# Mixture-of-experts slots of 256 rows with w1 as the stationary operand

## The edit

Slots have 256 rows (two tiles of 128), and there are NS = 39 of them. The up product has w1 as the stationary operand (12 matmuls of 256 columns: four pieces of F, three products each), so its result is h already turned, and the four transposes of h are gone. b1 becomes a bias per partition, added by the Gelu activation (four of 256 columns a slot instead of one of 512). h is written to SBUF, from where its high part (ScalarE) and its low part (VectorE) are made, each in two pieces of 128x512 a slot. For slots 8 and later the expert's high and low w1 (4 KB a partition, 512 KB in all) are copied by a DMA from SBUF to one of two staging places in SBUF, once the up product of the slot two before is done. w1 is not centred any more; the second layer norm's shift is by the mean instead. The split of w1 and w2 is made up to two steps earlier. `x`, `out` and `ys` are laid out so that one partition holds neighbouring tokens, so DMAs move pieces of 1 KB and 2 KB. The padding at the start writes 256 rows for each expert in two DMAs instead of 128 in one. The result of a slot is scattered by two indirect DMAs.

```diff
     BG = G * P // S
     TB = S // P
-    REGION = T + P
+    R = 2
+    SLOT = R * P
+    REGION = T + SLOT
     ROW = D + 1
-    NS = K * NT + E - 1
+    NS = K * T // SLOT + E - 1
     ESH = (E - 1).bit_length()
     U = 8
     NR = (NS + 1) // U
-    V = 2 * U
+    V = 11
     NREST = NS - E
     SENT_OUT = K * T
+    AHEAD = 3
     EARLY = NG - 2
     SCATTERED = 16 * G * K
     assert D == P and (NS + 1) % U == 0 and U * ESH <= 24 and NG % 2 == 0 and NG >= 4 and E == NG and E == U
 
-    x_v = x.rearrange("b (u p) f -> p (b u) f", p=P)
-    out_v = out.rearrange("b (u p) f -> p (b u) f", p=P)
-    ys_v = ys.rearrange("(k t p) f -> p k t f", k=K, p=P)
+    x_v = x.rearrange("b (p u) f -> p b (u f)", p=P)
+    out_v = out.rearrange("b (p u) f -> p b (u f)", p=P)
+    ys_v = ys.rearrange("(b p u k) f -> p b (u k f)", p=P, u=TB, k=K)
...
-        more = qk[:].rearrange("p a g f -> p (a g f)")
-        xt = [ring[:, j * ROW:(j + 1) * ROW] for j in range(U)] + [more[:, j * ROW:(j + 1) * ROW] for j in range(U)]
-        xTh = sb("xTh", [P, 2, P], F32R)
-        xTl = sb("xTl", [P, 2, P], F32R)
-        h = ring[:, U * ROW:U * ROW + 2 * F].rearrange("p (b f) -> p b f", b=2)
-        hTh = sb("hTh", [P, 2, F], F32R)
-        hTl = sb("hTl", [P, 2, F], F32R)
-        yfrom = U * ROW + 2 * F
-        spent = sq[:].rearrange("p a d -> p (a d)")
-        y = ([ring[:, yfrom + j * D:yfrom + (j + 1) * D] for j in range(U)]
-             + [spent[:, j * D:(j + 1) * D] for j in range(U)])
-
-        R = 4
-        yback = w1s[:].rearrange("p e f -> p (e f)").rearrange("p (r k g d) -> p r k g d", r=R, k=K, g=G)
+        ring = spare[:, 1024:]
+        xt = [ring[:, j * R * ROW:(j + 1) * R * ROW].rearrange("p (a f) -> p a f", a=R) for j in range(V)]
+        xTh = sb("xTh", [P, 2, SLOT], F32R)
+        xTl = sb("xTl", [P, 2, SLOT], F32R)
+        hThl = sb("hThl", [P, 2, 2, FC, SLOT], F32R)
+        hTh, hTl = hThl[:, 0], hThl[:, 1]
+        hT = w1s[:].rearrange("p e f -> p (e f)")[:, 0:2 * FC * SLOT].rearrange("p (q c t) -> p q c t", q=2, c=FC)
+        stage = sb("stage", [P, 2, 2, F], F32R)
+        stage_v = stage[:].bitcast(F32)
+        w1hl_v = w1hl[:].bitcast(F32)
+        spent = [qk[:].rearrange("p a g f -> p (a g f)"), sq[:].rearrange("p a d -> p (a d)")]
+        y = [t[:, j * R * D:(j + 1) * R * D].rearrange("p (a d) -> p a d", a=R)
+             for t, k in zip(spent, (2 * U * P // (R * D), U * P // (R * D))) for j in range(k)]
+        assert len(y) >= V
+
+        B = 4
+        yback = w1s[:].rearrange("p e f -> p (e f)").rearrange("p (r g k d) -> p r g k d", r=B, k=K, g=G)
+        xin_v = xin[:].rearrange("p (b u) f -> p b (u f)", u=TB)
...
-        psXT = [psX[:, 0:P], psO[:, 512:512 + P]]
-        psH = [psQK[:, 0:F], psQK[:, 512:512 + F]]
-        psHT = [psQ, psKV]
-        psY = [psO[:, 0:2 * D], psG[:, 0:2 * D]]
+        psXT = [psX[:, 0:SLOT], psO[:, 512:512 + SLOT]]
+        psH = [[psQK[:, 0:512], psQK[:, 512:1024]], [psQ[:], psKV[:]]]
+        psY = [psO[:, 0:512], psG[:]]
...
             sp.wait_ge(s_go, 3)
             arrived = sp.value_load(go[0:1, 0:1], min_val=(NG // 2 - 1) * SCATTERED, max_val=NG // 2 * SCATTERED)
-            sp.wait_ge(s_w1, E)
+            sp.wait_ge(s_b1, 1)
             for p in range(2):
                 sp.wait_ge(s_scat[p], arrived)
 
             def load(s, r):
                 v = s % V
-                after(sp, s_back[v], 16 * (s // V))
-                sp.dma_start(xt[v], xs[bass.ds(r, P), :]).then_inc(s_xt[v], 16)
+                after(sp, s_back[v], 16 * R * (s // V))
+                sp.dma_start(xt[v], xs[bass.ds(r, SLOT), :].rearrange("(p a) f -> p a f", a=R)).then_inc(s_xt[v], 16)
 
             for s in range(E):
                 load(s, s * REGION)
 
-            sp.wait_ge(s_pad, 16 * 2)
+            sp.wait_ge(s_pad, 16 * 2 * R)
             sp.wait_ge(s_ptab, 1)
             for e in range(E):
-                r = sp.value_load(ptab[0:1, e:e + 1], min_val=0, max_val=E * REGION - P)
-                sp.dma_start(xs[bass.ds(r, P), :], xs[E * REGION:E * REGION + P, :]).then_inc(s_pad2, 16)
+                r = sp.value_load(ptab[0:1, e:e + 1], min_val=0, max_val=E * REGION - SLOT)
+                sp.dma_start(xs[bass.ds(r, SLOT), :], xs[E * REGION:E * REGION + SLOT, :]).then_inc(s_pad2, 16)
 
             def region_row(s):
                 return sp.value_load(rtab[0:1, s - E:s - E + 1], min_val=0, max_val=E * REGION)
 
+            def weights(s):
+                e = sp.value_load(etab[0:1, s - E:s - E + 1], min_val=0, max_val=E - 1)
+                sp.wait_ge(s_psH, 2 * (s - 1))
+                sp.dma_start(stage_v[:, s % 2:s % 2 + 1], w1hl_v[:, bass.ds(e, 1), :, :]).then_inc(s_stage[s % 2], 16)
+
             sp.wait_ge(s_tab, 1)
+            weights(E)
             first = [region_row(E + j) for j in range(2)]
             sp.wait_ge(s_pad2, 16 * E)
             for p in range(2):
                 sp.wait_ge(s_scat[p], NG // 2 * SCATTERED)
             for s in range(E, NS):
                 load(s, first[s - E] if s - E < len(first) else region_row(s))
+                if s - AHEAD > E:
+                    weights(s - AHEAD)
+            for s in range(NS - AHEAD, NS):
+                weights(s)
 
             for v in range(V):
-                sp.wait_ge(s_back[v], 16 * ((NS - 1 - v) // V + 1))
+                sp.wait_ge(s_back[v], 16 * R * ((NS - 1 - v) // V + 1))
             for c in range(NG):
-                if c >= R:
-                    sp.wait_ge(s_o, c - R + 1)
-                for k in range(K):
-                    sp.dma_start(yback[:, c % R, k], ys_v[:, k, c * G:(c + 1) * G, :]).then_inc(s_yb[c % R], 16)
+                if c >= B:
+                    sp.wait_ge(s_o, c - B + 1)
+                sp.dma_start(yback[:, c % B].rearrange("p (b u) k d -> p b (u k d)", u=TB),
+                             ys_v[:, c * BG:(c + 1) * BG]).then_inc(s_yb[c % B], 16)
             sp.wait_ge(s_out, 16 * NG)
...
             for s in range(NS):
                 v = s % V
                 pool.wait_ge(s_y, s + 1)
-                pool.indirect_dma_start(
-                    out=ys, out_offset=bass.IndirectOffsetOnAxis(ap=xt[v][:, D:ROW].bitcast(I32), axis=0),
-                    in_=y[v], in_offset=None,
-                    bounds_check=ys_bound, oob_is_err=False).then_inc(s_back[v], 16)
+                for a in range(R):
+                    pool.indirect_dma_start(
+                        out=ys, out_offset=bass.IndirectOffsetOnAxis(ap=xt[v][:, a, D:ROW].bitcast(I32), axis=0),
+                        in_=y[v][:, a, :], in_offset=None,
...
-            def centre_w1(e):
-                if 0 <= e < E:
-                    pe.wait_ge(s_wb, 32)
-                    after(pe, s_w1, e)
-                    centred(psQ[:], w1s[:, e, :], b1row[0:1, e, :]).then_inc(s_psW, 1)
+            def turn_b1():
+                pe.wait_ge(s_wb, 16 * 2)
+                pe.transpose(psQ[:, 0:E * FC], b1s[:], ident[0:E * FC, 0:E * FC]).then_inc(s_psW, 1)
...
             def turn_in(s):
                 q, v = s % 2, s % V
                 pe.wait_ge(s_xt[v], (s // V + 1) * 16)
                 after(pe, s_xTl, s - 1)
-                pe.transpose(psXT[q], xt[v][:, 0:D], ident[:]).then_inc(s_psXT, 1)
-
-            def up(s, e):
+                for a in range(R):
+                    mm = pe.transpose(psXT[q][:, a * P:(a + 1) * P], xt[v][:, a, 0:D], ident[:])
+                mm.then_inc(s_psXT, 1)
+
+            def up(s):
                 q = s % 2
                 if s < E:
                     pe.wait_ge(s_w1l, s + 1)
+                    w = w1hl[:, s]
+                else:
+                    pe.wait_ge(s_stage[q], 16 * ((s - E) // 2 + 1))
+                    w = stage[:, q]
                 pe.wait_ge(s_xTl, s + 1)
-                after(pe, s_h, s - 1)
-                pe.matmul(psH[q], xTh[:, q, :], w1h[:, bass.ds(e, 1), :], start=True, stop=False)
-                pe.matmul(psH[q], xTh[:, q, :], w1l[:, bass.ds(e, 1), :], start=False, stop=False)
-                pe.matmul(psH[q], xTl[:, q, :], w1h[:, bass.ds(e, 1), :], start=False, stop=True).then_inc(s_psH, 1)
-
-            def turn_h(s):
-                q = s % 2
-                pe.wait_ge(s_h, s + 1)
-                after(pe, s_hTl, s - 1)
+                after(pe, s_h, 2 * (s - 1))
                 for c in range(FC):
-                    mm = pe.transpose(psHT[q][:, c * P:(c + 1) * P], h[:, q, c * P:(c + 1) * P], ident[:])
-                mm.then_inc(s_psHT, 1)
+                    at, to = slice(c * P, (c + 1) * P), psH[q][c // 2][:, c % 2 * SLOT:(c % 2 + 1) * SLOT]
+                    pe.matmul(to, w[:, 0, at], xTh[:, q, :], start=True, stop=False)
+                    pe.matmul(to, w[:, 0, at], xTl[:, q, :], start=False, stop=False)
+                    mm = pe.matmul(to, w[:, 1, at], xTh[:, q, :], start=False, stop=True)
+                    if c % 2:
```

(191 more changed lines are left out.)

49 lines of the change are left out of this document (26 added, 23 removed).

## What the kernel has to compute

```python
# x (16, 256, 128); Wq Wk Wv Wo (128, 128); Wg (8, 128); w1 (8, 128, 512); b1 (8, 512); w2 (8, 512, 128); b2 (8, 128)
x = x + attention(layernorm(x))            # 16 heads of 8, no softmax over keys
z = layernorm(x)
probs = softmax(einsum("bsh,eh->bse", z, Wg))
topk_w, topk_idx = top_k(probs, 2)
h = einsum("bsh,ehf->bsef", z, w1) + b1
h = gelu(h, approximate=False)
eo = einsum("bsef,efh->bseh", h, w2) + b2
out = x + sum(topk_w[..., None] * eo[topk_idx], axis=2)
```

## Baseline

| what | value |
| --- | --- |
| median of three runs | 316.59 us (313.09 to 317.6) |
| the profiled execution's own time | 313.36 us |
| its span | 311.5 us |
| busy: PE, DVE, ACT, POOL | 79%, 67%, 55%, 47% |
| first row tile of a slot turned on TensorE | at 117.7 us |
| PE busy from 160 to 270 us (51 slots' result scatters in it) | 110.0 of 110.0 us, granted clock 1.00 |
| in that stretch: DVE, ACT, POOL busy | 66.2, 64.8, 49.5 us |
| last matmul ends | at 281.5 us |
| from there to the end of the span | 30.0 us |

### Profiler output for the unedited kernel

The page is one execution under the profiler, slowest core; times in us unless marked ns, Lnnn a source line. Parts: engine busy times, 40 slices in busy tenths (PEclk is TensorE's granted clock), DMA queues, the critical chain, the costliest instruction groups (busy, mean ns, idle before and its releaser), DMA issues.

```text
span 311.5 us, 6496 instructions
## 1 busy us (share of the span) xinstructions
PE 247.3 (79%) x1594; PEld 206.7 (66%) x1594; DVE 209.5 (67%) x790; ACT 171.1 (55%) x392; POOL 147.0 (47%) x175
## 2 busy tenths in 40 slices
PE   3848998897988557939999999999999999993000
PEld 1636775666755314939899999999999999982000
DVE  3468999999999584844756656566565565653584
ACT  4344478775846373524565655656556566562453
POOL 4354027777777777623343444444444544443000
PEclk9987999998999556998999999999999999998555
DMA  3999101111111115323322222121211211000996
GB/s 83 202 349 303 63 8 52 55 51 51 54 51 42 55 50 119 90 65 78 93 63 69 55 60 64 56 71 53 64 56 59 67 54 35 31 26 4 283 341 185
DMA packets 33787, 28.13 MB, mean 90 GB/s; under 512 B 4411, under 2 KB 28617, under 8 KB 33751
## 3 DMA queue, kind: packets, MB, share of 16 engines
q1 hardware_dynamic: 23880, 16.58, 20.1%
q0 software_dynamic: 4320, 8.43, 8.1%
q10 hardware_dynamic: 5552, 2.69, 3.2%
HBM read 16.58 MB, written 12.10 MB: 92 GB/s over the span
## 4 chain that ended last, share of the span: by engine, by line
PE 51%; DVE 28%; DMA 10%; SPq 4%; issue 3%; ACT 2%; POOL 0%; DVEq 0%; POOLq 0%; ACTq 0%
PE psQK L625 6%; PE psQK L626 5%; PE psG L648 5%; PE psQK L627 5%; PE psQ L634 5%; PE psO L648 5%; PE psKV L634 4%; PE psG L651 4%; PE psO L651 4%; DMA w1s<-ys 4%; DMA xin<-in_L_attn_x 3%; DVE n L899 3%; DVE qk L914 2%; DVE n L909 2%; DVE stats L857 2%
## 5 line engine op out<-in xcount | busy, mean ns | idle before, releaser
L463 POOL DMA_INDIRECT xs<-row,slot x64 | 64.4, 1007 | 37.1 <-issue 19.0
L472 POOL DMA_INDIRECT ys<-ring x39 | 37.8, 970 | 49.8 <-DVE ring L1116 47.7
L472 POOL DMA_INDIRECT ys<-sq,qk x32 | 31.0, 970 | 38.6 <-DVE sq L1116 38.6
L785 ACT ACTIVATE ring<-psQK 128x512 f32<-128x512 f32 x71 | 42.8, 603 | 2.0 <-PE psQK L627 2.0
L1104 DVE TENSOR_TENSOR hTl<-psKV,hTh 128x512 fp32r<-128x512 f32 x35 | 24.2, 692 | 29.3 <-ACT hTh L777 27.6
L1104 DVE TENSOR_TENSOR hTl<-psQ,hTh 128x512 fp32r<-128x512 f32 x36 | 24.9, 691 | 28.2 <-ACT hTh L777 28.2
L777 ACT CAST hTh<-psQ 128x512 fp32r<-128x512 f32 x36 | 21.1, 586 | 32.7 <-PE psQ L634 32.7
L777 ACT CAST hTh<-psKV 128x512 fp32r<-128x512 f32 x35 | 20.5, 586 | 31.9 <-PE psKV L634 27.8
L625 PE MATMUL psQK<-w1h,xTh 128*128 (+1 forms) x71 | 34.7, 489 | 1.0 <-DVE xTl L1099 0.7
L626 PE MATMUL psQK<-w1l,xTh 128*128 (+1 forms) x71 | 28.8, 406 | 0.0
L627 PE MATMUL psQK<-w1h,xTl 128*128 (+1 forms) x71 | 28.6, 403 | 0.0
(11 more groups left out here) (193 smaller groups left out, 582.4 us busy)
## 6 DMA issues: line engine op xcount, KB each, us to landing
w1s<-ys SPq DMA_DIRECT2D x16, 256.0 KB, 5.1
ring<-xs SPq DMA_DIRECT2D x39, 64.5 KB, 1.9
qk<-xs SPq DMA_DIRECT2D x32, 64.5 KB, 1.8
w1s<-in_L_ffn_w SPq DMA_DIRECT2D x1, 2048.0 KB
out<-x ACTq DMA_DIRECT2D x8, 256.0 KB, 5.1
xs<-row,slot POOLq DMA_INDIRECT x64, 2.3
ys<-ring POOLq DMA_INDIRECT x39, 2.3
xs<-padrow ACTq DMA_DIRECT2D x1, 516.0 KB, 6.5
```

What stands on the lines that cost most here:

```text
L463: pool.indirect_dma_start(out=xs, out_offset=bass.IndirectOffsetOnAxis(ap=slot[:, p, j, k:k + 1], axis=0), in_=row[:, p, j, k, :], in_offs ...
L472: pool.indirect_dma_start(out=ys, out_offset=bass.IndirectOffsetOnAxis(ap=xt[v][:, D:ROW].bitcast(I32), axis=0), in_=y[v], in_offset=None, ...
L785: act.activation(h[:, b % 2, :], psH[b % 2], ACT.Gelu).then_inc(s_h, 1)
```

## Timing with the edit

The kernel now needs 6.6% less time.

The changed kernel took 295.21 us (median; 291.35 to 296.65) where the kernel before took 315.24 us (312.95 to 318.5) beside it. The ratio is 0.934, 95% interval 0.929 to 0.939: faster by 6.6%. The profiled execution has a span of 294.0 us, against 311.5. The trace before is of one of that kernel's faster executions (313.36 us, where the median is 315.24) and the trace after of one of the slower ones (295.85 us), so the two traces lie 2.5 us closer together than the medians do.

A forecast was written before the change was run, and what follows sets the result against it. TensorE was taken to bound the slots, VectorE and the scatters the start. Start 113 us, slots 144 (140 plus 4 added) and end 30 gave a span of 287 and a time of 289 us, 279 to 302 in 8 cases of 10.

The forecast's parts named there:

- The step on what a slot costs: Slots of 256 rows: 3.4 us on TensorE and 3.4 us on ScalarE, taken together as a period of 3.6 us.
- the 140 us given to the slots: All 39 slots of 256 rows at the forecast period of 3.6 us, before the 4 us added.
- The step on the start: Before the slots: without w1's centring, scatters of group 5 end at 107.13 us, first turn at about 112 instead of 117.7.
- the 6 us that were booked: Gain expected at the start: first turn of rows at about 112 us instead of 117.7.
- The step on slot 8: Slot 8 waits: its load stands behind a copy that waits for slot 6's up product; part of 4 us added.
- the 4 us that it added: Added to the slots for the slow clock at first, the wait of slot 8 and the longer drain.
- The rival that did not come: Slots: w1 copies of 512 KB take 10 us, 31 slots 65 us more, about 350 us; called unlikely, slower 0.04.
- The end: After the last matmul: stays at 30 us, longer pieces helping reads of ys, two scatters for the last slot costing a little.

## Looking back

### Why the forecast was near, and which steps of it were wrong

**Main cause: TensorE bounds the slots, and the turning of h left it.** The kernel went from 315.2 to 295.2 us, and in the traces the slots went from 163.9 to 143.6 us. With w1 as the stationary operand the up product gives h already turned, so the four transposes of h in a slot are gone. A slot of 128 rows took 2.14 us of TensorE, 0.44 of it for four transposes; a slot of 256 rows takes 3.46 us. By these, 71 x 2.14 = 152 us became 39 x 3.46 = 135 us. With three of the four transposes left out of the old kernel, at the old slot size, a slot took 1.88 us on average where it had been 2.16, and the kernel 298.8 us, beside 317.2 us with them. With eight transposes added to each new slot it took 4.33 us and the kernel 326.4 us, against 295.2 us. Both ways the time followed TensorE's work: of 23 us taken out 18.4 came off, and of 34 us put in 31 came on.

**What the slot size cost.** 39 slots of 256 are 78 row tiles where there were 71, since each of 8 experts may leave a slot unfilled. Seven tiles of 1.73 us are 12 us: turning gives back 71 x 0.44 = 31 us, the padding takes 12, and 2 us come from 1.73 against 1.70 us a tile. That is the 17 us of full flow. The slots as a whole gave 20.3 us. Of the other 3 us some 1.6 come from old slots that took longer than 2.14 us, every eighth by 0.1 to 0.2 us (the mean from 160 to 250 us was 2.16), and the rest is in the ends and in the wait at slot 8, where TensorE stood for 4.8 us before and for 2.96 after. That the larger slot by itself is a loss is worked out here, not tried by a run.

**The step on what a slot costs held on TensorE, and was too high on ScalarE.** The forecast had 3.4 us on TensorE and 3.4 on ScalarE, and took 3.6 us for the two together. TensorE's was right. ScalarE was busy for 74.9 of 90 us (83%), 2.9 us a slot, with TensorE never idle: by their busy time the Gelu of 256 columns with a bias took 0.395 us each (31.6 us for 80), not 0.45, and the two casts of h from SBUF 0.573 us each (44.7 us for 78). So nothing came on top of TensorE's work, the period was 3.46 us, and the 140 us given to the slots should have been 135.

**The step on the start failed.** It said that without the centring of w1 VectorE would be free sooner, that the scatters of the sixth group of tokens, the last that the first slots need, run without gaps and would end at 107 us as before, and that the first tile would be turned at 112 us. It was turned at 119.8 us, and the first up product began at 122.3. The scatters did move: the first of all began at 46.5 instead of 44.1 us, the first of the sixth group waited 2.66 us for the rows that ScalarE writes, and the last of that group started at 114.1 instead of 106.2 us. The steps of the first stage had become longer although they held less work: the reduction of the squares, which VectorE makes once a step, started for the last time at 100.3 instead of 92.0 us.

How much of this the change did is less sure than these two traces make it look. Two other traces of the old first stage have that last scatter at 110.6 and 110.4 us and the first up product at 122.7 and 122.9 us. Beside those the changed start is no later. But in no trace is it earlier by the 6 us that were booked.

**What goes with the longer steps is TensorE's clock.** With 58 fewer matmuls between 40 and 100 us TensorE had a mean granted clock of 0.77 instead of 0.97, so it spent a good part of that time at 1.2 GHz instead of 2.4 GHz, and its products stand on the path between VectorE's steps. With the matmuls of the centring put back as filler in six steps, nobody reading their result, the clock was 0.89, the last reduction began at 97.4 us, the first up product at 120.7 us, and the kernel took 291.1 us, 4 us less than without. The granted clock of whole executions points the same way: of twelve executions of the changed kernel four had 0.88 and took 291.4 to 294.0 us, eight had 0.86 and took 294.7 to 296.7 us, and the four with the filler had 0.88 to 0.90 and took 290.1 to 293.0 us. (Seven executions of the old kernel, between 0.88 and 0.90, show no such order.) So the lower clock is a part of the loss.

It is not shown that the missing matmuls are all of it. The old kernel's own first stage ran at 0.97 in one execution and at 0.89 in another, and with its centring taken out at 0.86. No run tried what the splits of w1 and w2, made up to two steps sooner, and the small operations that came in do to a step. Over all eight traces a lower clock goes with a later last reduction: 0.97 with 92.0 us, 0.86 to 0.89 with 96.1 to 97.4, 0.77 with 100.1 to 100.8, 0.74 with 101.3. The four traces of the changed first stage without filler, half of the padding left out in one, lie at 0.74 to 0.77, those with the centring's matmuls at 0.89 or more. Even with a better clock the slots would not have started at 112 us: in the run with filler the first tile waited for the scatters and the load of rows until 119.0 us.

**The step on slot 8 was right in kind.** The forecast had a wait there, within the 4 us that it added for the slow clock at first, this wait and the drain. Slot 8 is the first whose w1 is copied. The load of its rows stands in the queue behind the copy, and the copy waits for the up product of slot 6, though its staging place has had no reader yet. TensorE stood for 2.96 us there, and the clock fell: 0.66 from 145 to 155 us. With the wait left out for the first two copies the gap was 1.08 us, the clock 1.00, the slots 4.8 us shorter, and the kernel took 289.6 us instead of 295.2. The Trainium skill, "TensorE: Matmul & The Clock Gate", section "HAM oscillation — how this bites in real kernels", describes a kernel in which waits for a DMA of about 3 to 5 us lie between bursts of matmuls, and each burst starts at the lower clock. The trace agrees, with a wait of 2.96 us, at the short end of that, and matmuls at half the clock behind it.

**The rival that did not come.** The copies of w1 would have made it 350 us had they taken 10 us. They landed in 3.0 us (median), and some 5.1 us lay between the issue of a copy and its first use (183.19 and 188.31 us for one of them), while the DMA engines moved 222 GB/s on average. The reads of 256 KB that took 5.1 us were sent many at a time, and their figure did not carry over to one copy.

**The end, and how the sum came near.** The end was forecast to stay, and did: 28.0 and 28.1 us. It had been put at 30 us because the last matmul before was taken to end at 281.5 us, where it ends at 283.5. In sum the forecast was 113 us for the start, 144 for the slots and 30 for the end; the trace has 122.3, 143.6 and 28.1. The start was 9 us too early and the end 2 us too long, which is the error of 6 to 7 us. That the 144 us fit is luck: the slot's period was 0.14 us too long, 5 us over 39 slots, and what is lost at slot 8 and at both ends was 8.7 us and not 4.

### What to carry to other kernels

When one engine has no idle time over a long stretch, price the change by that engine's own pieces, the padding of larger tiles included, and check the sum by a run that takes out or adds only the piece in question. When matmuls leave a stretch that TensorE does not bound, don't book the time as gain: look at the granted clock of that stretch first, as the remaining matmuls on the path may come to run at half of it. Before a few microseconds in one stage are put down to a change, compare that stage in more than one trace of each kernel. And a wait written the same for all rounds should be looked at in the first rounds, where it may guard nothing and stand ahead of other work in its queue.

### What the runs showed of the hardware

- Less work on TensorE made a stage no faster: with the centring matmuls of seven experts taken out of the old kernel, and the rest unchanged, the first up product began at 122.9 us, no sooner than with them (119.6 and 122.7 us in two traces), and the time was 317.4 us beside 317.1 us.
- A gap of 2.96 us was followed by matmuls at 1.2 GHz (0.21 us each instead of 0.12, for all twelve of the next up product), one of 1.08 us at the same place was not; the gap itself was the smaller part of the 4.8 us.
- A copy of 512 KB from SBUF to SBUF, 4 KB a partition, landed in 3.0 us (median of 31) with other transfers under way, and TensorE had no idle time beside it (busy for 90.0 of 90 us).
- The same first stage, in traces of two kernels that differ only in their slots, had a mean granted clock of 0.97 and of 0.89 from 40 to 100 us, and its last step began 4.4 us apart.
